# A graph layer and a mixture of experts on one core: routing the first token tiles while the node table is still being built

## The diff under test

The first group is now seven token tiles. Their rows of x, destination and source, are gathered straight from x at the start (`gather_first`), turned and multiplied among the 49 table tiles (14 items more, `ITEMS`: kind 0 gives the transformed row, kind 1 the four source scores, kind 2 a table tile) and put into `gx` without passing through the table; the layer norm's scale of those rows is applied to the scores and to `hrec`. VectorE, ScalarE and TensorE route this group in between the table tiles, and GpSimd scatters it at the ninth of the 14 stores. There are nine groups (7, 4, 3, 7, 7, 7, 7, 4, 3), the levels are at 7, 15, 21, 35 and 49 row tiles, and `PLAN` places a group's work over seven row tiles where it was nine. The weights are loaded straight into the low part's place and split in place; the subtraction moves from VectorE to GpSimd, and all eight splits lie in the table stage. The bias of the first product, and that of the second for the first 45 row tiles, is added by a matmul of a one-hot column (one per row tile, repeated over 128 columns) with the bias rows as a high and a low half; for those 45 tiles ScalarE copies the result out, and after them VectorE adds the bias as before.

```diff
+PRING = 3
+CHUNKS = 3
+GATHERED = 3
...
-SIZES = (4, 3, 7, 7, 7, 7, 7, 7)
-FULL = (1, 2, 3, 4, 5)
-BEFORE = 2
-IN_A = 6
...
-FAST = (((2, 2, 2), (2, 2, 2), (0, 0, 0), (2, 2, 2), (2, 0, 0), (2, 0, 0)),
-        ((1, 0), (0, 0), (4, 3), (0, 0), (4, 3), (0, 0)), 4, 1)
-WIDE = (((1, 1, 1), (1, 1, 1), (1, 1, 1), (1, 1, 1), (0, 0, 0), (1, 1, 1), (1, 1, 1), (1, 1, 0), (1, 1, 0)),
-        ((1, 0), (0, 0), (0, 0), (0, 0), (4, 3), (0, 0), (2, 2), (2, 1), (0, 0)), 7, 4)
-PLAN = {2: (1, FAST), 3: (7, WIDE), 4: (16, WIDE), 5: (25, WIDE), 6: (34, WIDE), 7: (43, WIDE)}
+SIZES = (7, 4, 3, 7, 7, 7, 7, 4, 3)
+FULL = (0, 1, 2, 3, 4)
+EARLY_BIAS = 45
+SECOND = (((0, 0), (1, 7), (0, 15)), ((0, 0), (1, 0), (0, 8)), 2, 2, 1)
+THIRD = (((0, 11), (4, 4), (2, 2)), ((0, 1), (3, 0), (3, 0)), 2, 2, 2)
+SEVEN = (((1, 0), (1, 3), (3, 3), (1, 0), (0, 2), (3, 3), (0, 2), (1, 0)),
+         ((0, 1), (0, 0), (0, 0), (4, 3), (0, 0), (3, 4)), 6, 7, 5)
+FOUR = (((1, 0), (4, 3), (3, 1), (0, 4), (4, 0), (0, 2), (1, 0)), ((0, 1), (0, 0), (0, 4), (0, 0), (4, 0)), 5, 6, 4)
+THREE = (((1, 0), (4, 3), (3, 1), (0, 4), (4, 0), (0, 2), (1, 0)), ((0, 1), (0, 0), (0, 3), (0, 0), (3, 0)), 5, 6, 4)
+PLAN = {1: (3, SECOND), 2: (5, THIRD), 3: (8, SEVEN), 4: (15, SEVEN), 5: (22, SEVEN), 6: (29, SEVEN), 7: (36, FOUR),
+        8: (42, THREE)}
...
+            def gather_first(k):
+                if k >= GATHERED:
+                    pool.wait_ge(a_turn, PLACE[k - GATHERED, 1] + 1)
+                    pool.wait_ge(a_stat, k - GATHERED + 1)
+                at, t = k // GT, k % GT
+                for i in range(2):
+                    pool.indirect_dma_start(gathered(k, i), None, x,
+                                            bass.IndirectOffsetOnAxis(edge[:, at, i * GT + t:i * GT + t + 1], 0)
+                                            ).then_inc(a_rows[k % GATHERED], 16)
+            pool.wait_ge(s_edge, 16)
+            for k in range(GATHERED):
+                gather_first(k)
+            pool.memset(eqt[:, :], 0.0).then_inc(s_const, 1)
...
+            def split_low(e):
+                at = slice(e * WIDTH, (e + 1) * WIDTH)
+                for i, (hi, lo) in enumerate(((w1hi, w1lo), (w2hi, w2lo))):
+                    pool.wait_ge(s_whi, 2 * e + 1 + i)
+                    pool.tensor_tensor(lo[:, at], lo[:, at].bitcast(F32), hi[:, at].bitcast(F32), ALU.subtract
+                                       ).then_inc(s_wlo, 1)
...
-                pool.tensor_copy(al[:, g * GT:(g + 1) * GT, :], xt[:, g % 2, :, TW:TW + H]).then_inc(a_al, 1)
-            pool.wait_ge(s_edge, 16)
-            for s in range(2):
-                pool.wait_ge(a_store[s], 16 * len(range(s, SEVENS, 2)))
+            for k in range(GATHERED, FIRST):
+                gather_first(k)
+            for c in range(2 * SEVENS):
+                copy_chunk(c)
+                if c < E:
+                    split_low(c)
+                if c == 8:
+                    scatters(0)
+            for i in range(CHUNKS):
+                pool.wait_ge(a_store[i], 16 * len(range(i, 2 * SEVENS, CHUNKS)))
             pool.wait_ge(a_alstore, 16 * SEVENS)
-            gathers(0, START[2] + 4)
-            scatters(0)
-            scatters(1)
-            gathers(START[2] + 4, START[4])
-            for g in range(2, GROUPS):
+            issued = FIRST
+            for g in range(1, GROUPS):
+                until = START[min(GROUPS, g + 2)]
+                gathers(issued, until)
+                issued = until
                 scatters(g)
-                if g + 2 < GROUPS:
-                    gathers(START[g + 2], START[g + 3])
             for k in range(NT):
                 combine(k)
...
             def split_high(e):
-                act.wait_ge(s_w[e % 2], 32 * (e // 2 + 1))
-                act.activation(w1hi[:, e * WIDTH:(e + 1) * WIDTH], wst[:, e % 2, 0, :], ACT.Copy).then_inc(s_whi, 1)
-                act.activation(w2hi[:, e * WIDTH:(e + 1) * WIDTH], wst[:, e % 2, 1, :], ACT.Copy).then_inc(s_whi, 1)
...
+                at = slice(e * WIDTH, (e + 1) * WIDTH)
+                act.wait_ge(s_w[e], 32)
+                act.activation(w1hi[:, at], w1lo[:, at].bitcast(F32), ACT.Copy).then_inc(s_whi, 1)
+                act.activation(w2hi[:, at], w2lo[:, at].bitcast(F32), ACT.Copy).then_inc(s_whi, 1)
...
+            def product_out(i):
+                k, kind = ITEMS[i]
+                act.wait_ge(a_prod, i + 1)
+                if kind == 0:
+                    act.activation(gx[:, SLOT[k], 0:TW], row_bank(i)[:, 0:TW], ACT.Copy).then_inc(a_out, 1)
+                elif kind == 1:
+                    act.activation(gx[:, SLOT[k], TW:GW], row_bank(i)[:, 0:H], ACT.Copy).then_inc(a_out, 1)
+                else:
+                    seven, c = k // GT, CHUNK[k]
+                    if k % GT == 0:
+                        act.wait_ge(a_rstd, seven + 1)
+                    if c >= CHUNKS and k % GT in (0, CUT):
+                        act.wait_ge(a_store[c % CHUNKS], 16 * (c // CHUNKS))
+                        act.wait_ge(a_cp, c - CHUNKS + 1)
+                    act.activation(chunk_tile(k), row_bank(i)[:, 0:AW], ACT.Copy,
+                                   scale=a_scale[:, seven % 2, k % GT:k % GT + 1]).then_inc(a_out, 1)
...
+                for g in range(GROUPS):
                     yield from group(g)
+            rest = groups()
+            split_high(0)
+            for i in range(len(ITEMS)):
+                turned_out(i)
+                if i:
+                    product_out(i - 1)
+                if i == 3:
+                    split_high(1)
+                if i == 5:
+                    act.wait_ge(s_brows, 64)
+                    act.activation(br[:, :], btmp[:, :], ACT.Copy).then_inc(s_bhi, 1)
+                if i in (8, 16, 26, 30, 34, 38):
+                    split_high({8: 2, 16: 3, 26: 4, 30: 5, 34: 6, 38: 7}[i])
+                if i == 18:
+                    run(rest, 1)
+                if i in (29, 31, 33, 34, 35, 36, 37):
+                    run(rest, 1)
+                if i in (40, 41, 42, 43, 44, 45, 46):
+                    run(rest, 1)
+            product_out(len(ITEMS) - 1)
...
+            def y_out(j):
+                act.wait_ge(p_y, j + 1)
+                if j >= YR:
+                    act.wait_ge(p_yst[j % YR], 16 * (j // YR))
+                act.activation(yb[:, j % YR, :], bank[5 + j % 2][:, 0:D], ACT.Copy).then_inc(p_yout, 1)
...
+                if 2 <= j < EARLY_BIAS + 2:
+                    y_out(j - 2)
...
+            def one_hot(lev):
+                dve.wait_ge(s_oht, lev + 1)
+                at = slice(READY[lev - 1] if lev else 0, READY[lev] if lev < NF else TILES)
+                dve.tensor_copy(oh[:, at], oh_bank[:, at]).then_inc(s_oh, 1)
...
+                    yield
+                    rstd(ln[5][:, 0:2 * m], rst[:, N, :].rearrange("p t a -> p (t a)"))
+                    yield
+                    dve.wait_ge(a_out, PLACE[FIRST - 1, 1] + 1)
+                    t.did(dve.tensor_tensor(sc2[:, N, :, :],
+                                            gx[:, b0:b0 + m, MW:GW].rearrange("p t (a h) -> p t a h", a=2),
+                                            rst[:, N, :].unsqueeze(3).to_broadcast([P, m, 2, H]), ALU.mult))
+                    t.wait()
+                    t.did(dve.tensor_tensor(sc[:, N, :], sc2[:, N, 0, :], sc2[:, N, 1, :], ALU.add))
+                else:
+                    for k in range(START[g], START[g + 1]):
+                        dve.wait_ge(s_gath[SLOT[k]], 32 * (use(k) - (SLOT[k] < FIRST)))
+                    t.did(dve.tensor_tensor(sc[:, N, :], gx[:, b0:b0 + m, MW:TW], gx[:, b0:b0 + m, TW:GW], ALU.add))
...
+            half = slice(P // 2, P)
+            dve.tensor_tensor(br[half, :], btmp[half, :], br[half, :].bitcast(F32), ALU.subtract).then_inc(s_blo, 1)
+            stats(5)
+            stats(6)
             dve.wait_ge(s_gb, 16)
-            dve.wait_ge(s_const, 23)
-            for e in range(SEVENS - 3, E - 2):
-                split_low(e)
-            for part, _ in enumerate(group(0)):
-                if part == 11:
-                    split_low(E - 2)
-            split_low(E - 1)
-            for _ in group(1):
-                pass
-            def groups():
-                for g in range(BEFORE, GROUPS):
-                    yield from group(g)
-            def add_bias1(j):
-                dve.wait_ge(p_h, j + 1)
-                if j >= 2:
-                    dve.wait_ge(p_hT, j - 1)
-                lev = level(j)
-                if j == 0:
-                    dve.wait_ge(s_bias, 32)
-                if j == 0 or level(j - 1) < lev:
-                    dve.wait_ge(s_lev, lev + 1)
-                e = dve.value_load(ti[j:j + 1, 2, lev:lev + 1], min_val=0, max_val=(E - 1) * HID)
-                dve.tensor_tensor(hb[:, j % 2, :], bank[1 + j % 2][:, :], b1bc[:, ds(e, HID)], ALU.add
-                                  ).then_inc(p_bias, 1)
-                return e
```

(223 more changed lines are left out.)

358 lines of the change are left out of this document (174 added, 184 removed).

## The computation

```python
def gnn(x, edge_index, weight, attn_l, attn_r):          # x is layer-normed
    xt = (x @ weight).reshape(-1, heads, 64)              # 4 heads
    alpha_l = einsum('ehd,hd->eh', xt[row], attn_l)
    alpha_r = einsum('ehd,hd->eh', xt[col], attn_r)
    alpha = softmax(leaky_relu(alpha_l + alpha_r, 0.01), axis=1)
    tmp = einsum('nh,nhd->nd', alpha[:n], xt[col[:n]])
    return broadcast_to(tmp[:, None, :], (n, heads, 64)).reshape(n, 256)

def ffn(x, gate_w, gate_b, W1, b1, W2, b2):               # x is layer-normed
    probs = softmax(x @ gate_w + gate_b)
    top2_vals, top2_idx = top_k(probs, 2)                 # cw: those values, 0 elsewhere
    for e in range(8):
        h = gelu(x @ W1[e] + b1[e])                       # 256 -> 512
        acc += cw[:, e:e + 1] * (h @ W2[e] + b2[e])       # 512 -> 256
    return acc

x = x + gnn(layernorm(x), ...)
x = x + ffn(layernorm(x), ...)
```

## Where the time went without the edit

| | before |
|---|---|
| median of 3 runs | 699.61 us (698.47 to 700.37) |
| the profiled execution | 699.63 us, span 697.9 us |
| PE busy | 488.9 us (70%) |
| DVE busy | 432.9 us (62%) |
| ACT busy | 292.4 us (42%) |
| POOL busy | 300.4 us (43%) |
| first product of the expert loop | 152.38 us after the start, by the chain of waits |
| last turn of a row tile's x | 643.9 us |

### One profiled run, no edit

One profiled execution on the slowest core, in us unless ns is written; L12 is line 12 of the kernel. 1 busy time (PEld: TensorE's weight loads), 2 busy tenths in 40 slices (PEclk: granted clock), 3 DMA queues, 4 the chain that ended last, 5 costly groups with the idle time before them and its releaser, 6 DMA issues.

```text
span 697.9 us, 13012 instructions
## 1 busy us (share of the span) xinstructions
PE 488.9 (70%) x2936; PEld 410.7 (59%) x2936; DVE 432.9 (62%) x1356; ACT 292.4 (42%) x651; POOL 300.4 (43%) x328
## 2 busy tenths in 40 slices
PE   6988700027505877697778988798999999999500
PEld 4766500016404767576667876697899987777400
DVE  4576417717522867488677886855566677777742
ACT  1677704205502564454655546543344434333100
POOL 1000047477067106727747470520000277766673
PEclk9999955558856999799999999999999999999855
DMA  4589696432323343634635443333222478877783
GB/s 139 198 291 313 196 363 231 136 111 81 125 78 116 107 131 122 209 97 143 226 125 175 153 151 114 121 105 129 70 77 77 142 219 256 247 236 232 213 252 99
DMA packets 84887, 115.25 MB, mean 165 GB/s; under 512 B 14516, under 2 KB 72780, under 8 KB 84560
## 3 DMA queue, kind: packets, MB, share of 16 engines
q1 hardware_dynamic: 56368, 67.51, 30.3%
q0 software_dynamic: 13328, 33.15, 15.6%
q10 hardware_dynamic: 15120, 13.77, 5.9%
HBM read 65.52 MB, written 48.95 MB: 164 GB/s over the span
## 4 chain that ended last, share of the span: by engine, by line
PE 38%; DVE 17%; issue 15%; ACT 8%; DMA 7%; POOL 6%; DVEq 3%; SPq 2%; ACTq 2%; POOLq 0%
PE bank L1062 6%; PE bank L1146 5%; PE bank L1150 4%; PE bank L1128 4%; PE bank L1147 4%; PE bank L1124 4%; PE bank L1125 4%; PE bank L1135 4%; DVE hb L961 3%; POOL dispatched_rows L479 3%; PE bank L1029 3%; DVEq L960 3%; ACT hThi L606 3%; DVE xr L988 2%; ACT bank L562 2%
## 5 line engine op out<-in xcount | busy, mean ns | idle before, releaser
L479 POOL DMA_INDIRECT dispatched_rows<-gx,posi x98 | 100.9, 1029 | 140.8 <-DVE posi L917 89.0
L494 POOL DMA_INDIRECT gx<-expert_rows,posi x98 | 98.7, 1007 | 130.0 <-DMA expert_rows<-yb 99.0
L1146 PE MATMUL bank<-w2hi,hThi 128*128 x420 | 120.9, 318 | 31.7 <-ACT hThi L606 28.6
L600 ACT ACTIVATE hb<-hb 128x512 f32<-128x512 f32 x105 | 66.3, 631 | 128.2 <-DVE hb L961 118.1
L980 DVE TENSOR_TENSOR hTlo<-bank,hThi 128x512 fp32r<-128x512 f32 x105 | 72.3, 688 | 71.8 <-ACT hThi L606 71.7
L1147 PE MATMUL bank<-w2lo,hThi 128*128 x420 | 112.2, 292 | 0.0
L1146 PEld LDWEIGHTS bank<-w2hi,hThi 128*128 128x128 f32 x420 | 82.3, 196 | 44.0 <-issue 42.7
L961 DVE TENSOR_TENSOR hb<-bank,b1bc 128x512 f32<-128x512 f32 x105 | 72.3, 688 | 47.5 <-PE bank L1128 28.9
L1124 PE MATMUL bank<-w1hi,xThi 128*128 x210 | 97.3, 463 | 1.1 <-ACT xThi L596 1.1
L596 ACT ACTIVATE xThi<-bank 128x256 fp32r<-128x256 f32 x105 | 40.2, 383 | 134.3 <-PE bank L1029 134.3
L1125 PE MATMUL bank<-w1lo,xThi 128*128 x210 | 86.8, 413 | 0.0
(11 more groups left out here) (167 smaller groups left out, 773.7 us busy)
## 6 DMA issues: line engine op xcount, KB each, us to landing
xin<-dispatched_rows SPq DMA_DIRECT2D x105, 128.0 KB
expert_rows<-yb ACTq DMA_DIRECT2D x105, 128.0 KB
w_stage<-w SPq DMA_DIRECT2D x16, 512.0 KB, 7.2
transformed_rows<-xt SPq DMA_DIRECT2D x7, 1036.0 KB, 5.6
xa<-x SPq DMA_DIRECT2D x7, 896.0 KB, 6.3
xr<-gnn_rows SPq DMA_DIRECT2D x49, 128.0 KB, 3.6
out<-xr SPq DMA_DIRECT2D x49, 128.0 KB, 3.2
xr<-x SPq DMA_DIRECT2D x6, 896.0 KB, 7.3
```

Of the source, the lines that this page charges most:

```text
L479: pool.indirect_dma_start(xs, bass.IndirectOffsetOnAxis(posi[:, k, i:i + 1], 0), gx[:, SLOT[k], 0:D], None, bounds_check=XS_ROWS - 1, oob_ ...
L494: pool.indirect_dma_start(gx[:, c + i * GT, 0:D].bitcast(I32), None, ys, bass.IndirectOffsetOnAxis(posi[:, k, i:i + 1], 0), bounds_check=X ...
L1146: pe.matmul(o, lhs, weights(w2hi, at, c * D, D), start=c == 0, stop=False)
```

## On the chip

Change in run time: +0.57%.

The changed kernel takes 702.72 us (median of 20 runs, 699.18 to 706.86) against 699.12 us before: a ratio of 1.0057, 95% interval 1.0041 to 1.0074. It is slower by 0.6%, where 60 us less was forecast.

What follows compares the result with a forecast made beforehand. TensorE was taken to be nearly idle in three stretches: before the loop, awaiting the second scatters, and behind the loop. Loop start 108, row tile 7 at 165, row tile 49 at 368, last row tiles 614, plus tail 25: 640 us, 603 to 677.

Steps and rivals of the forecast that it cites:

- The table ends near 105 us: Table stage before the expert loop: 14 more items, splits and waits for gathered rows move its end from 76 to 105 us.
- the start of 76 us: Table stage: the end before the change, 76 us, to which the forecast added its extra work.
- The 14 further items and four more splits: Table stage: 56 more matmuls add about 13 us; four weight splits and some waits for gathered rows about 16.
- The loop starts 42 us earlier: Start of the expert loop: first group already scattered, so near 108 us instead of 150.
- The next term: Loop start to row tile 7: second starvation stays, gathers await the whole table; row tile 7 near 165 us instead of 217.
- Row tiles 7 to 49 at 4.6 us, plus 10 us of waiting: Interleaved stretch: 42 row tiles take 193 us, plus some 10 us waiting for the last level, reaching 368 us.
- From row tile 49 to the end, 271 us: Last 56 row tiles at 4.4 us take 246 us; the tail shrinks from 43 to about 25 us.
- The strongest way to the other side: GpSimd splits and gathers stall the table to 140 us, loop starves at 5.5 us per row tile: 705 us; slower 0.05.

## Looking back

### Why the prediction was wrong

**The main cause that the kernel came out slower, and not faster, is that the subtraction of the weights' low parts was moved to GpSimd, beside VectorE's routing work.** With that one part undone, and all else of the change kept, the kernel took 682.4 us, 2.5% less than before the change (ratio 0.9747, 0.9717 to 0.9777); as changed it took 702.7, 0.6% more. So this part costs 20 us and turns a gain into a small loss. The row that shows how: a VectorE multiplication of 7 elements per partition took 2.02 us while a subtraction of 2.34 us ran on GpSimd, and 0.17 us with the subtraction elsewhere; three multiplications of the first group took 6.74 us in place of 2.42. Cutting GpSimd's subtractions to 8 columns, which leaves most of the low parts unsplit, gave 684.0 us, which is the same saving, although moving them to VectorE adds 16 instructions of 1.2 us to it. So it is the place of the work that costs, and not its amount. Nor is it a longer queue of GpSimd: ScalarE waited for GpSimd's copies in the table stage for 6.0 us as changed and 6.1 us with the subtractions on VectorE, while its wait for VectorE's scale fell from 13.1 to 2.0 us. The Trainium skill has the rule, in SBUF — State Buffer, Who interferes with whom: the two engines contend only for a shared port pair, and "it's an exclusive lock". This trace agrees in the lock, and shows no ports: the multiplication of 7 elements starts beside a subtraction, at 47.49 us, and ends at 49.51, where the subtraction ends at 49.49.

Step by step:

- **The table ends near 105 us: wrong, it ended at 151.3.** This is the step that failed: its sum had no term for routing the first group inside the table stage, nor for GpSimd's subtractions beside that. Together they were worth 29.5 us: with the first group's routing behind the table and the subtractions cut to 8 columns, the stage ended at 121.8. Alone, the subtractions added 5.5 us to 121.8 (127.3) and the routing 9.8 (131.6), so about 14 us come from the two meeting (each mark is from one execution, and runs of one kernel lay up to 7 us apart). The other terms: the start of 76 us was the end of a stretch of steady work, and the last product before ended at 85.4. The 14 further items and four more splits were put at 29 us, and came with the slower loads to 36 (121.8 against 85.4). Of these, 29.5 us are there when the first seven table tiles and the 14 items have been turned: the third load of x, which goes out then, is issued at 50.7 us instead of 21.2. The other 7 us come behind that, where most of the splits lie and the loads of x take 10.7 us to land instead of 6.3 (9.5 as changed). All eight experts' weights are loaded in the stage, where six were, but no run shows whether they are what slows these loads.
- **The loop starts 42 us earlier: wrong, 12 us later.** Most of that follows from the first step. But the loop was also put 3 us behind the table, and it began 12.1 us behind, when the first row tile's x landed. The next term was right: 57 us forecast from the first row tile to row tile 7, 56 measured, since the second group's gathers wait for the whole table.
- **Row tiles 7 to 49 at 4.6 us, plus 10 us of waiting: wrong, 244 us instead of 203.** The wait for the last level, in front of row tile 49, is 15 us; with that level put back to row tile 63 these row tiles took 229 us. The pace of 4.6 was read from a later stretch; before the change these row tiles took 205 us, 4.9 each. Leaving that wait aside, they now take 5.4 us. The bias matmuls are not the reason: without them the same row tiles took 241 us. What costs the other 21 us or so over the 205, the denser plan or the smaller levels, was not tried and stays open.
- **From row tile 49 to the end, 271 us: 240 measured, so this was too pessimistic.** TensorE is busy all the time there, at 3.8 us per row tile, where 4.4 was forecast. Without the bias matmuls those row tiles took 11.5 us less. The earlier start of the result gathers is real: with the last level put back to row tile 63 the wait in front of row tile 49 went away, but 56.7 us followed the last turn instead of 32.6, and the kernel took 715.6 us.
- **The strongest way to the other side** named the in-place splits on GpSimd, a table end at 140 us and 705 us in all. That is nearly what happened, but the forecast gave it one chance in twenty.

With the subtractions on VectorE, row tile 7 comes at 198.8 us and the end at 682.0. The forecast had 165 and 640, so this cause explains about 20 of some 60 us of error. The rest is another 34 us up to row tile 7 and 41 us between row tiles 7 and 49, less 31 us that the end gave back.

### What to carry to other kernels

Elementwise work moved from VectorE to GpSimd is not free just because GpSimd was idle: look for what VectorE does in the same stretch, since small operations with long ones beside them lose most (0.17 us became 2.0 to 2.3 us here). Work put into a stage whose queues run in order can cost more than its own time (two parts that alone added 5.5 and 9.8 us to the table added 29.5 together): follow what stands behind it in each queue before counting it as hidden. A wait that an early start makes can still pay, as the early last level did; take the end of the program, and not the wait, as the measure.

### What the runs showed of the hardware

Not every VectorE operation was held up by GpSimd. In the changed kernel's timeline, the ranks are added from PSUM in 0.22 us during a subtraction, and the next operation on SBUF operands alone waits until the subtraction ends. During the following one, a reduction of 128x112 elements takes 0.27 us, as long as elsewhere, and a cast of 128x14 takes 1.89 us:

```profile
110.35 2.36 POOL L554 TENSOR_TENSOR w1lo<-w1lo,w1hi 128x1024 fp32r<-128x1024 f32 x1
...
110.44 0.22 DVE L1068 TENSOR_TENSOR rank<-bank,filled 128x56 f32<-128x56 f32 x1
...
110.77 2.08 DVE L1072 TENSOR_TENSOR mask<-mask,rank 128x112 f32<-128x112 f32 x1
112.67 2.37 POOL L554 TENSOR_TENSOR w2lo<-w2lo,w2hi 128x1024 fp32r<-128x1024 f32 x1
112.87 0.27 DVE L1075 TENSOR_REDUCE posf<-mask 128x14 f32<-128x112 f32 x1
113.18 1.89 DVE L1081 CAST posi<-posf 128x14 int32<-128x14 f32 x1
```

The subtraction of 128x1024 elements took 2.34 us on GpSimd undisturbed and 1.22 us on VectorE.
